# Two more split pairs of layer 1's tiles in the last six periods, with their low parts on GpSimd

## What was changed

In bodies 13 to 15 (two periods each, the last six), layer 1's steps 3 and 4 have the units P and P where they had N and P: two more pairs per period, twelve in all, are rounded by ScalarE, get their low parts from GpSimd, and take three fp32r matmuls per tile. Units are named by their first tile instead of their kind, since a step can now have two P units. The weights of these tiles are split too, once, at the start: layer 1's split weights grow from 12 tiles to 16. The first 26 periods contract as before.

```diff
+LATE, LATE_SPLIT = 13, (3, 4)
...
 def units_of(it, k):
     if isinstance(it, int) and it < 0:
         return [("N", 0, step_of(k)["products"][0][2])]
-    return step_of(k)["units"]
+    units = step_of(k)["units"]
+    if isinstance(it, int) and it >= LATE and step_of(k)["layer"] == 1 and step_of(k)["n"] in LATE_SPLIT:
+        return [("P", first, n) for _, first, n in units]
+    return units
...
 def split_tiles(layer):
-    tiles = [(s["n"], b) for s in PERIOD if s["layer"] == layer for kind, b0, n in s["units"] if kind != "N"
-             for b in range(b0, b0 + n)]
+    tiles = [(s["n"], b) for s in PERIOD if s["layer"] == layer for kind, b0, n in s["units"]
+             if kind != "N" or (layer == 1 and s["n"] in LATE_SPLIT) for b in range(b0, b0 + n)]
     return tiles
...
         def low_by_pool(it, k):
             pool = nc.gpsimd
             p = parts(k)
-            first = [b for m, b, _ in units_of(it, k) if m == "P"][0]
-            at = pair_slot(it, k, "P")
-            pool.wait_ge(high_done, count("high", it, (k, "P")))
-            pool.tensor_tensor(zl[0:p, at, :, :], z[0:p, z_slot(k, first):z_slot(k, first) + 2, :],
-                               zh[0:p, at, :, :].bitcast(f32), ALU.subtract).then_inc(low_pool, 1)
+            for kind, first, _ in units_of(it, k):
+                if kind != "P":
+                    continue
+                at = pair_slot(it, k, first)
+                pool.wait_ge(high_done, count("high", it, (k, first)))
+                pool.tensor_tensor(zl[0:p, at, :, :], z[0:p, z_slot(k, first):z_slot(k, first) + 2, :],
+                                   zh[0:p, at, :, :].bitcast(f32), ALU.subtract).then_inc(low_pool, 1)
```

More of the change, by code:

```diff
@@ L102, in events @@
     if what == "high":
-        return [(k, m) for k in ks for m, _, _ in units_of(it, k) if m != "N"]
-    return [(k,) for k in ks for m, _, _ in units_of(it, k) if m == what]
+        return [(k, b0) for k in ks for m, b0, _ in units_of(it, k) if m != "N"]
+    return [(k, b0) for k in ks for m, b0, _ in units_of(it, k) if m == what]
 def count(what, it, key):
@@ L151, in v_users, with pair_slot @@
     return {key: frozenset([0]) for key in events("V", it)}
-def pair_slot(it, k, m):
-    return events("high", it).index((k, m)) % NPAIR
+def pair_slot(it, k, b0):
+    return events("high", it).index((k, b0)) % NPAIR
 def pair_users(it):
@@ L299, in round_high @@
                     continue
-                at = pair_slot(it, k, kind)
-                last = before(it, pair_users, (k, kind))
+                at = pair_slot(it, k, first)
+                last = before(it, pair_users, (k, first))
                 if last is not None:
-                    bit, (bk, bkind) = last
-                    bfirst = [b for m, b, _ in units_of(bit, bk) if m == bkind][0]
-                    act.wait_ge(main_done, count("unit", bit, (bk, bfirst)))
+                    bit, key = last
+                    act.wait_ge(main_done, count("unit", bit, key))
                 act.wait_ge(mul_done, count("product", it, (k, "V" if kind == "V" else "S")))
@@ L352, in multiply @@
                     else:
-                        pools.append((order_of(it, bit), events("P", bit).index((bk,)), count("P", bit, (bk,))))
+                        pools.append((order_of(it, bit), events("P", bit).index((bk, bb)), count("P", bit, (bk, bb))))
                 if mains:
@@ L359, in multiply @@
             else:
-                last = before(it, v_users, (k,))
+                last = before(it, v_users, (k, first))
                 if last is not None:
@@ L369, in low_by_vector @@
             dve = nc.vector
-            at = pair_slot(it, k, "V")
-            dve.wait_ge(high_done, count("high", it, (k, "V")))
+            first = [b for m, b, _ in units_of(it, k) if m == "V"][0]
+            at = pair_slot(it, k, first)
+            dve.wait_ge(high_done, count("high", it, (k, first)))
             dve.tensor_tensor(zl[:, at, :, :], zv[:, :, :], zh[:, at, :, :].bitcast(f32),
@@ L435, in contract @@
                 else:
-                    pe.wait_ge(low_of(kind), count(kind, it, (k,)))
+                    pe.wait_ge(low_of(kind), count(kind, it, (k, first)))
                 for b in range(first, first + n):
@@ L548, in pool_body @@
                     take_indices(*half(it, c + 6))
-                if any(m == "P" for m, _, _ in units_of(it, k)):
-                    low_by_pool(it, k)
+                low_by_pool(it, k)
                 if exists(it, c + 6):
```

## The program it belongs to

```python
e = stack([tbl_f[ids[:, f]] for f in range(40)], axis=1)             # 512 x 40 x 32
h0 = relu(einsum('bid,bjd,ijs->bsd', e, e, W0) + b0)                 # 128 outputs
next_hidden, direct0 = h0[:, :64, :], h0[:, 64:, :]
direct1 = relu(einsum('bid,bjd,ijs->bsd', e, next_hidden, W1) + b1)  # 128 outputs
z = sum(concatenate([direct0, direct1], axis=1), axis=-1)
y = relu(relu(concatenate([z, dense_ctx], 1) @ W_top1 + b_top1) @ W_top2 + b_top2) @ W_top3
```

## The kernel as it stood

| | before |
|---|---|
| median of 3 runs | 746.08 us (744.7 to 746.3) |
| the profiled execution: time, span | 745.41 us, 743.6 us |
| busy in the span: TensorE, VectorE, GpSimd, ScalarE | 93%, 82%, 81%, 56% |
| chain that ended last: TensorE, GpSimd | 86%, 5% |
| 644 to 665 us (21 us): busy TensorE, VectorE, GpSimd | 21.00, 19.34, 14.27 us |
| 695 to 710 us (15 us): busy TensorE, VectorE, GpSimd | 15.00, 13.58, 8.99 us |
| last matmul of layer 1 starts at | 724.28 us |

### Its profile

How to read it: one execution, slowest core, us unless ns; L and a number is a source line. 1 busy time by engine, 2 the same in 40 slices (tenths; PEclk the granted TensorE clock), 3 DMA queues, 4 the chain that set the end, 5 groups by cost and what they waited for, 6 DMA issues and landing times.

```text
span 743.6 us, 8487 instructions
## 1 busy us (share of the span) xinstructions
PE 691.0 (93%) x2276; PEld 432.8 (58%) x2276; DVE 612.3 (82%) x421; ACT 415.6 (56%) x548; POOL 603.2 (81%) x383
## 2 busy tenths in 40 slices
PE   0374989999999999999999999999999999999998
PEld 0121656666666666666666666666666666666664
DVE  1257479999999999999999999999999999997860
ACT  1113465666665566566666556656666655665442
POOL 5623969999999999999999999999999997666550
PEclk9986899999999999999999999999999999999999
DMA  5678999999999988888898888888889888744200
GB/s 139 179 180 200 219 218 210 202 206 208 197 205 214 211 193 189 199 191 196 196 218 201 191 191 185 199 192 200 191 191 218 207 192 191 179 100 100 56 0 1
DMA packets 78173, 133.03 MB, mean 179 GB/s; under 512 B 42238, under 2 KB 45566, under 8 KB 70094
## 3 DMA queue, kind: packets, MB, share of 16 engines
q1 hardware_dynamic: 72624, 128.06, 77.0%
q0 software_dynamic: 5120, 2.63, 2.1%
q10 hardware_dynamic: 414, 2.17, 0.9%
HBM read 95.07 MB, written 4.20 MB: 134 GB/s over the span
## 4 chain that ended last, share of the span: by engine, by line
PE 86%; POOL 5%; DMA 4%; issue 2%; SPq 2%; ACT 0%; POOLq 0%
PE acc L441 38%; PE acc L446 15%; PE acc L447 15%; PE acc L448 15%; DMA fields<-rows 3%; POOL rows L409 3%; POOL zl L397 2%; PE acc L715 1%; SPq L473 1%; DMA idx_base<-idx_base_dram 1%; DMA rows<-table_dram,idx_slot 0%; SPq L498 0%; PE xr L710 0%; PE xr L707 0%; SPq L478 0%
## 5 line engine op out<-in xcount | busy, mean ns | idle before, releaser
L397 POOL TENSOR_TENSOR zl<-z,zh 128x1024 fp32r<-128x1024 f32 x186 | 442.8, 2390 | 49.5 <-ACT zh L309 46.2
L441 PE MATMUL acc<-z,raw 128*128 128x512 f32 (+1 forms) x728 | 350.9, 603 | 37.3 <-DVE z L366 37.3
L366 DVE TENSOR_TENSOR z<-xr,h 128x2048 f32<-128x2048 f32 (+1 forms) x160 | 297.3, 1860 | 39.6 <-ACT xr L292 20.7
L309 ACT ACTIVATE zh<-z 128x1024 fp32r<-128x1024 f32 x186 | 196.8, 1058 | 149.0 <-DVE z L366 99.4
L441 PEld LDWEIGHTS acc<-z,raw 128*128 128x128 f32 (+1 forms) x728 | 139.9, 193 | 144.0 <-issue 127.7
L446 PE MATMUL acc<-zh,w1h 128*128 128x512 f32 x384 | 204.2, 532 | 12.1 <-POOL zl L397 12.1
L409 POOL DMA_INDIRECT rows<-table_dram,idx_slot x160 | 155.1, 969 | 33.1 <-issue 28.6
L366 DVE TENSOR_TENSOR z<-xr,r 120x2048 f32<-120x2048 f32 x64 | 126.5, 2015 | 38.8 <-DMA r<-fields 29.1
L447 PE MATMUL acc<-zh,w1l 128*128 128x512 f32 x384 | 153.5, 400 | 0.0
L448 PE MATMUL acc<-zl,w1h 128*128 128x512 f32 x384 | 153.1, 399 | 0.0
L446 PEld LDWEIGHTS acc<-zh,w1h 128*128 128x128 f32 x384 | 73.3, 191 | 58.2 <-issue 28.7
(11 more groups left out here) (36 smaller groups left out, 175.3 us busy)
## 6 DMA issues: line engine op xcount, KB each, us to landing
x<-fields SPq DMA_DIRECT2D x32, 1280.0 KB
h<-hd SPq DMA_DIRECT2D x128, 256.0 KB, 5.9
r<-fields SPq DMA_DIRECT2D x32, 768.0 KB
s<-fields SPq DMA_DIRECT2D x64, 192.0 KB
r<-fields SPq DMA_DIRECT2D x32, 192.0 KB
s<-fields SPq DMA_DIRECT2D x64, 48.0 KB
rows<-table_dram,idx_slot POOLq DMA_INDIRECT x160
fields<-rows SPq DMA_DIRECT2D x32, 80.0 KB
```

The costliest lines, as they stand in the source:

```text
L309: act.activation(zh[0:p, at, :, :], source, ACT.Copy).then_inc(high_done, 1)
L366: dve.tensor_tensor(to, x, other, ALU.mult).then_inc(mul_done, 1)
L397: pool.tensor_tensor(zl[0:p, at, :, :], z[0:p, z_slot(k, first):z_slot(k, first) + 2, :], zh[0:p, at, :, :].bitcast(f32), ALU.subtract).th ...
L441: mm = pe.matmul(acc, raw[:, place * S0:(place + 1) * S0], z[0:p, z_slot(k, b), :], start=start, stop=stop)
```

## Expected

GpSimd's burst of four subtractions was expected to set the end: 0.6 us lost in periods 26 to 28, 2.4 us in 29 to 31 and 0.2 us for weights sum to 3.2 us, 749.3 us, 8 in 10 between 745.8 and 751.3 us.

## Measured

About level: a run takes 0.39% more time than it did.

The changed kernel took 748.07 us (median of 6 runs, 747.53 to 749.06) against 745.10 us for the kernel before in the same runs: ratio 1.0039, 95% interval [1.0026, 1.0052]. It is slower by 3.0 us, between 1.9 and 3.9 us.

What follows compares the result with a forecast made beforehand.

Steps and rivals of the forecast that it cites:

- TensorE's saving: TensorE in the late periods: splitting a pair saves 0.34 us, twelve pairs 4.1 us, counting only if inputs still come.
- Periods 26 to 28: Ring of four delays the burst 1.32 us; a 0.8 to 0.9 us stall eats 0.68 us saved; 0.6 us lost in all.
- Periods 29 to 31: VectorE's step-0 product waits for slots freed by GpSimd's second subtraction; layer 1 ends at 726.9, not 724.5: 2.4 us lost.
- that loop: Periods 29 to 31, through the product slots: 4.9 us, then 11.5 us to the next burst, plus 0.2: a 16.6 us turn.
- the last burst begins two turns on: Periods 29 to 31: from 682.66, two 16.6 us turns put the last burst at 715.9, near the earlier 716.40 us.
- The weights: Start of the kernel: the larger weight split may add 0.2 us.
- The sum: Whole kernel: 0.6 + 2.4 + 0.2 = 3.2 us lost, giving 749.3 us.
- The other side: Earlier slot release lets VectorE run ahead; only the last burst exposed, 2.5 us kept: 743.6 us; over 0.2% faster: 0.12.

## Afterwards

### Why the prediction was right

**The main cause.** GpSimd needs 2.39 us for the subtraction of a pair, and TensorE only 1.39 us to contract it. The change puts four of these subtractions in a row (steps 3 and 4 of each late period), so TensorE, which had next to no idle time there, catches up with GpSimd and waits. In the last six periods its waits for low parts grew by 8.6 us (2.8 to 11.4 us), against 4.1 us saved by twelve cheaper pairs (0.34 us each). The stretch from GpSimd's first subtraction of period 26 to TensorE's first matmul after layer 1 grew by 4.6 us (111.68 to 116.28 us). With the twelve added subtractions cut to half their columns and all else left in place, it became 6.4 us shorter than in the changed kernel and 1.8 us shorter than before the change; the whole then took 741.83 us against 743.56 us.

**TensorE's saving.** The prediction took 0.34 us a pair from the distance of matmul starts. It is there: TensorE's busy time fell by 3.9 us (691.0 to 687.1 us), and with the added subtractions halved a period of 26 to 28 fell by 0.60 us (20.64 to 20.04 us) of the 0.68 us that two pairs should save. In the changed kernel it doesn't reach the end.

**Periods 26 to 28.** In these layer 0 still runs beside layer 1. The prediction said that a ring of four pair slots lets the burst begin only 1.3 us after step 0's pair is contracted, that TensorE then stalls 0.8 to 0.9 us, and that each period loses 0.2 us. Measured: 20.86 us a period against 20.64 us, 0.67 us in all against the 0.6 us predicted. TensorE waited for GpSimd once in each, some 1.0 us; the 0.22 us lost and the 0.68 us saved make a stall of 0.90 us. With a ring of five slots the period took 20.48 us, so the ring is part of the cause. The burst then followed VectorE's product of step 3; what kept that product from coming earlier, and the period from falling to the 20.0 us of the halved subtractions, stays open.

**Periods 29 to 31.** Where layer 1 runs alone, VectorE's product of step 0 has to wait until GpSimd's second subtraction of step 3 in the period ahead frees the product slots. (By the kernel's slot numbers step 0 takes step 3's slots in every period; it is here that no product of layer 0 comes between.) The prediction made that loop 16.6 us, and from the last burst to the end of layer 1 11.05 us. The turn from period 30's burst to 31's was 16.59 us (15.58 us before), and 16.60 us with either change of the pair ring; with the added subtractions halved it was 15.29 us. The end took 10.99 us (8.11 us before). With the last period left as it was, the end took 9.69 us and the turn stayed at 16.58 us: 1.3 us of the end's loss are the last burst's own, 1.6 us come with TensorE out of period 30.

**The term that was mis-sized.** The step "the last burst begins two turns on" took both turns at 16.6 us. The first, from period 29 to 30, took 18.19 us. Body 14 (periods 28 and 29) uses 18 pairs, and body 15 starts the ring of four again at slot 0, so the first rounding of period 30 has to wait for a slot used only two pairs earlier (2.67 us idle on ScalarE). With the ring going on instead, that turn took 16.62 us, and the stretch was 1.5 us shorter. The kernel before has the same restart, with 14 pairs, and its turn was as long (18.16 us), but for another reason. These are its rounding and the product ahead of it:

```profile
691.71 1.06 ACT L309 ACTIVATE zh<-z 128x1024 fp32r<-128x1024 f32 x1 [4.88 <-DVE z L366]
```

```profile
689.32 2.29 DVE L366 TENSOR_TENSOR z<-xr,h 128x2048 f32<-128x2048 f32 x1 [4.14 <-PE acc L441]
```

There the rounding waited for the product, and the product 4.14 us for TensorE to free its slots. In the changed kernel the product waits only 2.35 us, now for GpSimd, and what is gained there the restart takes back. The part from period 29's burst to the end of layer 1 therefore lost 3.9 us (45.77 us against 41.85 us), where 2.4 us were predicted.

**The weights.** The 0.2 us allowed for the longer split at the start did not show: with the split weights alone the kernel took 744.12 us against 743.56 us, ratio 1.0002 [0.9991, 1.0013].

**The sum.** Predicted were 3.2 us more (749.3 us, from a kernel before at 746.1 us); the first measurement gave 3.0 us (1.9 to 3.9 us), 748.07 us against 745.10 us. The stretch itself is 4.6 us longer (116.28 and 116.36 us in two profiles, 111.68 us before), and a second measurement of the same kernel gave a ratio of 1.0056 [1.0042, 1.0070], 4.2 us. So the agreement to 0.2 us with the first is partly luck: a term 1.5 us too small met a measurement at the low end. The direction and the mechanism hold; the cost is rather 4 than 3 us.

**The other side.** The prediction's strongest way to a faster kernel was that slots freed earlier by GpSimd let VectorE run ahead, so that only the last burst is exposed. These are VectorE's products of step 0, periods 30 and 31, in the kernel after:

```profile
685.81 2.29 DVE L370 TENSOR_TENSOR z<-xr,h 128x2048 f32<-128x2048 f32 x1 [2.35 <-POOL zl L404]
...
704.01 2.29 DVE L370 TENSOR_TENSOR z<-xr,h 128x2048 f32<-128x2048 f32 x1 [2.19 <-POOL zl L404]
```

Before the change they began at 689.32 and 704.90 us, after waits of 4.14 and 1.39 us for TensorE. Now they wait 2.35 and 2.19 us for GpSimd. Counted from the burst's start, period 30's product comes earlier than before (4.87 against 6.66 us), as this way to a faster kernel had it, and the restart of the ring then takes the gain back. Period 31's comes later (4.88 against 4.08 us): there GpSimd's second subtraction frees the last of the slots later than TensorE's raw tiles did, and the turn grew by 1.0 us.

**GpSimd's price.** A subtraction of 128x1024 took 2.39 us on GpSimd and 1.21 us on VectorE in the same trace, a factor of 1.97. The Trainium skill, page "GPSIMD Engine Reference", section "Elementwise — side-by-side cycle accounting", measured 1.96 for a `tensor_tensor` add of fp32 at N=2048; this trace agrees. GpSimd's time did not grow in a row or beside VectorE: four took 9.47 us, 2.37 us each, and before the change a single one took 2.39 us under VectorE's product (716.40 us) and 2.37 us with VectorE idle (720.32 us). The Trainium skill, page "SBUF — State Buffer", section "Who interferes with whom", says that a VectorE instruction with at most one input in SBUF, outside VectorE's two-port modes, doesn't contend with GpSimd. VectorE's products here have x in PSUM and only h in SBUF, and the trace agrees (2.39 against 2.37 us).

### What to carry to other kernels

An engine that is idle a third of the time (GpSimd was busy for 71.85 of the 112 us from 612 to 724 us before the change) can still be too slow for what it is given, if the work comes in a burst that can't start far enough ahead of the bottleneck: compare its time per item with the consumer's (2.39 us against 1.39 us) over the longest run of items, and ask what may start the run. When an engine takes over the freeing of a buffer, follow the loop through that buffer, and look at the places where a ring's numbering starts anew. Measure the stretch in which the change acts, between two instructions of the trace, when the start of the kernel varies by as much as the effect.

### What the runs showed that was not expected

The start varies by itself: up to the first instruction of the stretch the profiled executions took 610.4 to 613.7 us, though what they do up to there differs at most in the weight split, whose cost did not show. For a single execution that is as large as the effect sought. Between that instruction and the end of layer 1 two executions of the same kernel differed by 0.08 us (116.28 and 116.36 us).

A fifth slot in the pair ring gave 0.38 us a period in periods 26 to 28, half of what the ring seemed to withhold (0.8 us, from 20.86 us to the 20.0 us of the halved subtractions).
